# Later outer products, moved pad clearing, and other counts of constant products in a two-layer transformer block

## The edit

The outer products of the linear attention wait for `s_shifted`, which counts VectorE's shifted copies, instead of `s_l_output`, which counts TensorE's output products. The clearing of `stack`'s pad follows the outer products, that of `va` follows the quotients and the first bias, each for the next turn; only the first turn still clears at its start. Of the constant products, one is added ahead of the turning of the router weights, one between the stack transposes, two among the second scores (the first of them behind a wait for the whole query stack), and two between the quotients' transposes; in each layer of the local attention three become one.

```diff
--- before.py
+++ after.py
@@ -546,22 +546,29 @@
             pool.wait_ge(s_setup, SET)
 
 
-            def pair_turn(i):
-
-                xT = xTs[i % 2]
-
-                def of(s, n):
-
-                    return PER_TURN[s.num] * i + n
+            def stack_padded():
 
                 nc.gpsimd.memset(stack[:, :, :, 51:SLOT], 0.0)
 
+            def values_padded(i):
+
                 nc.gpsimd.memset(va[:, :, :, :], 0.0).then_inc(s_padded, 1)
-                pool.wait_ge(s_padded, of(s_padded, 1))
+                pool.wait_ge(s_padded, 2 * i + 1)
                 for e in range(2):
                     last = nc.gpsimd.memset(va[:, :, e, 9 * e + DH:9 * e + DH + 1], 1.0)
                 last.then_inc(s_padded, 1)
 
+            def pair_turn(i):
+
+                xT = xTs[i % 2]
+
+                def of(s, n):
+
+                    return PER_TURN[s.num] * i + n
+
+                if i == 0:
+                    stack_padded()
+                    values_padded(0)
                 pool.wait_ge(s_projection_out, of(s_projection_out, 2))
                 nc.gpsimd.tensor_scalar(kf_min[:, :], flat(kf), 0.0, None, ALU.min).then_inc(s_c_k_min, 1)
                 for l in range(LAYERS):
@@ -581,7 +588,7 @@
                             raw = qk[:, m, :, :].rearrange("p h d -> p (h d)")
                             nc.gpsimd.tensor_tensor(square(m), raw, raw, ALU.mult).then_inc(s_l_squared_pool, 1)
 
-                pool.wait_ge(s_l_output, of(s_l_output, NB * LAYERS))
+                pool.wait_ge(s_shifted, of(s_shifted, 2 * NB * LAYERS))
                 pool.wait_ge(s_c_k_feature, of(s_c_k_feature, 1))
                 for t in range(T):
                     nc.gpsimd.tensor_tensor(
@@ -589,6 +596,8 @@
                         kf[:, t, :].rearrange("p (h a) -> p h a", h=H).unsqueeze(3).to_broadcast([128, H, DH, DH]),
                         vc[:, t, :].rearrange("p (h d) -> p h d", h=H).unsqueeze(2).to_broadcast([128, H, DH, DH]),
                         ALU.mult).then_inc(s_c_outer, 1)
+                if i + 1 < TURNS:
+                    stack_padded()
 
                 pool.wait_ge(s_c_times_q, of(s_c_times_q, 4))
                 p4 = prod[:, 1, :].rearrange("p (a d) -> p a d", d=DH)
@@ -600,6 +609,9 @@
 
                 pool.wait_ge(s_normal, of(s_normal, 5 * NB))
                 nc.gpsimd.tensor_scalar(xT[:, :], xT[:, :], bog[:, :], None, ALU.add).then_inc(s_bias_added, 1)
+                if i + 1 < TURNS:
+                    pool.wait_ge(s_c_quotient, of(s_c_quotient, T))
+                    values_padded(i + 1)
                 pool.wait_ge(s_normal, of(s_normal, 6 * NB))
                 nc.gpsimd.tensor_scalar(xT[:, :], xT[:, :], bdg[:, :], None, ALU.add).then_inc(s_bias_added, 1)
 
@@ -691,6 +703,7 @@
                     context(1, 5, w_a[:, 2, :])
                     if before:
                         before["fill"](2)
+                        kept_awake(1, 0)
                         before["weights_turned"]()
                         kept_awake(4, 0)
                     else:
@@ -712,6 +725,9 @@
                     pe.wait_ge(s_projection_out, of(s_projection_out, 1))
                     kept_awake(3, 6)
                     for t in range(T):
+                        if t == 2:
+                            pe.wait_ge(s_k_stack_out, of(s_k_stack_out, T))
+                            kept_awake(1, 4)
                         if t >= 2:
                             pe.wait_ge(s_q_stack_out, of(s_q_stack_out, t - 1))
                         stack_transposed(1, t, (5, 6)[t % 2])
@@ -801,11 +817,14 @@
                     pe.wait_ge(s_row_parts, 6)
                     pe.wait_ge(s_second_weights, 4 * 16)
                     scores_A(0)
+                    pe.wait_ge(s_q_stack_out, of(s_q_stack_out, T))
+                    kept_awake(1, 6)
                     scores_A(1)
                     pe.wait_ge(s_k_stack_out, of(s_k_stack_out, T))
                     context(2, 7, w_c[:, 1, :])
                     experts(3)
                     scores_A(2)
+                    kept_awake(1, 6)
                     scores_A(3)
                     pe.wait_ge(s_projection_out, of(s_projection_out, 2))
                     context(3, 7, w_c[:, 2, :])
@@ -1041,7 +1060,7 @@
                         hidden(0, 1)
                         output(1)
                         hidden(0, 2)
-                        kept_awake(3, 0)
+                        kept_awake(1, 0)
                         centre_pe(hflat, 1, 1, s_shifted, 2 * NB * l + NB + 2)
                         var_pe(2 + l, 1, 1)
                         contracted(0)
@@ -1083,6 +1102,8 @@
                     kept_awake(3, 7)
                     for b in range(NB):
                         for t in range(TPB * b, TPB * b + TPB):
+                            if t % TPB:
+                                kept_awake(1, 7)
                             pe.wait_ge(s_c_quotient, of(s_c_quotient, t + 1))
                             last = tr(bank[6 * b][:, 128 * t:128 * t + 128], nv[:, t, :], ident)
                         last.then_inc(s_c_quotient_turned, 1)
```

More of the change, by code:

```diff
@@ L546, in _ @@
             pool.wait_ge(s_setup, SET)
+            def stack_padded():
+                nc.gpsimd.memset(stack[:, :, :, 51:SLOT], 0.0)
+            def values_padded(i):
+                nc.gpsimd.memset(va[:, :, :, :], 0.0).then_inc(s_padded, 1)
+                pool.wait_ge(s_padded, 2 * i + 1)
+                for e in range(2):
+                    last = nc.gpsimd.memset(va[:, :, e, 9 * e + DH:9 * e + DH + 1], 1.0)
+                last.then_inc(s_padded, 1)
             def pair_turn(i):
@@ L555, in of @@
                     return PER_TURN[s.num] * i + n
-                nc.gpsimd.memset(stack[:, :, :, 51:SLOT], 0.0)
-                nc.gpsimd.memset(va[:, :, :, :], 0.0).then_inc(s_padded, 1)
-                pool.wait_ge(s_padded, of(s_padded, 1))
-                for e in range(2):
-                    last = nc.gpsimd.memset(va[:, :, e, 9 * e + DH:9 * e + DH + 1], 1.0)
-                last.then_inc(s_padded, 1)
+                if i == 0:
+                    stack_padded()
+                    values_padded(0)
                 pool.wait_ge(s_projection_out, of(s_projection_out, 2))
```

## The program it belongs to

```python
for l in range(DEPTH):                       # local attention and feed-forward, DEPTH = 2
    x = _layer(x, wqkv[l], q_scale[l], k_scale[l], wo[l], ln_g[l], ln_b[l], w1[l], b1[l], w2[l], b2[l])
...
# in _layer, behind the attention
x = x + o @ wo
h = shift_token(x)                           # half of the features comes from the token before
h = (h - mu) / jnp.sqrt(var + 1e-05) * lg + lb
...
# linear attention, a step for each token
Si = Si + jnp.einsum('bhd,bhk->bhdk', k, v)  # the outer products, 8 x 8 in each of 16 heads
Zi = Zi + k
num = jnp.einsum('bhd,bhkd->bhk', q, Si)
Vi = num / (q * Zi + EPS_CAUSAL)             # the quotient
...
x = x + jnp.tanh(g_xattn[0]) * _L0_xattn_ref(_layernorm(x), ctx, ctx, Wq, Wk, Wv)
x = x + jnp.tanh(g_ffn[0]) * _L0_ffn_ref(_layernorm(x), ...)
x = x + jnp.tanh(g_xattn[1]) * _L1_xattn_ref(_layernorm(x), ctx, ctx, ...)
x = x + jnp.tanh(g_ffn[1]) * _L1_ffn_ref(_layernorm(x), ...)   # router, top 8 of 32 experts
```

## Baseline

| what | value |
|---|---|
| median of 3 runs | 1287.26 us (1285.71 to 1287.83) |
| the profiled execution's own time | 1279.74 us |
| its span in the trace | 1277.9 us |
| TensorE (PE) busy | 1069.2 us, 84% |
| VectorE busy | 763.8 us, 60% |
| ScalarE (ACT) busy | 544.3 us, 43% |
| GpSimd busy | 229.5 us, 18% |
| chain that ended last | PE 60%, DVE 26%, ACT 9%, issue 4% |
| granted TensorE clock, one turn: 541 to 580 us | 1.00 in every stretch |
| 580 to 584, 584 to 588 us | 0.52, 0.63 |
| 588 to 616 us | 1.00 in every stretch |
| 616 to 620, 620 to 624, 624 to 628 us | 0.71, 0.86, 0.57 |

### Profiler output for the unedited kernel

The page is one execution under the profiler, slowest core; times in us unless marked ns, Lnnn a source line. Parts: engine busy times, 40 slices in busy tenths (PEclk is TensorE's granted clock), DMA queues, the critical chain, the costliest instruction groups (busy, mean ns, idle before and its releaser), DMA issues.

```text
span 1277.9 us, 17657 instructions
## 1 busy us (share of the span) xinstructions
PE 1069.2 (84%) x6708; PEld 618.6 (48%) x6708; DVE 763.8 (60%) x1569; ACT 544.3 (43%) x1060; POOL 229.5 (18%) x248
## 2 busy tenths in 40 slices
PE   4888888877998898887799888887789888888788
PEld 3445646543343564654343465564534346466422
DVE  3847384466856738455775655735567564663566
ACT  3464354433444355434253446342525344535221
POOL 3014041220003205031000412321100040322100
PEclk9899999988999999998899999999989999999889
DMA  8120000001221000000012000000111200000021
GB/s 240 33 35 1 1 1 1 1 1 36 60 54 30 1 2 1 1 1 29 24 52 50 25 1 1 2 1 0 35 34 51 42 1 1 1 1 1 1 91 51
DMA packets 60868, 31.72 MB, mean 25 GB/s; under 512 B 38189, under 2 KB 51184, under 8 KB 60784
## 3 DMA queue, kind: packets, MB, share of 16 engines
q1 hardware_dynamic: 59684, 30.42, 8.9%
q10 hardware_dynamic: 972, 0.16, 0.1%
q0 software_dynamic: 128, 0.01, 0.0%
HBM read 28.02 MB, written 2.36 MB: 24 GB/s over the span
## 4 chain that ended last, share of the span: by engine, by line
PE 60%; DVE 26%; ACT 9%; issue 4%; ACTq 0%; DMA 0%; DVEq 0%
PE bank L1122 4%; PE bank L1129 4%; PE bank L952 4%; PE bank L852 4%; PE bank L1025 3%; PE bank L938 3%; PE bank L1133 3%; PE bank L912 3%; PE bank L773 2%; PE bank L983 2%; DVE mx L1737 2%; PE bank L953 2%; PE bank L631 2%; PE bank L671 2%; DVE mx L1608 2%
## 5 line engine op out<-in xcount | busy, mean ns | idle before, releaser
L573 POOL TENSOR_TENSOR arena<-arena,rot 128x256 f32<-128x256 f32 x64 | 52.5, 821 | 594.8 <-ACT arena L1325 594.8
L671 PE MATMUL bank<-cf 128*128 128x512 f32 x208 | 99.9, 604 | 0.0
L1928 DVE SCALAR_TENSOR_TENSOR arena<-bank,vcol,wb 128x512 f32<-128x512 f32 x64 | 48.1, 751 | 82.1 <-ACT arena L1450 55.3
L852 PE MATMUL bank<-w_qkv,hT 128*128 128x512 f32 x192 | 88.7, 601 | 7.8 <-DVE hT L1634 5.1
L1277 ACT ACTIVATE PT<-bank 128x512 f32<-128x512 f32 x128 | 69.5, 595 | 59.0 <-PE bank L758 58.8
L1450 ACT ACTIVATE arena<-bank,vhalf 128x512 f32<-128x512 f32 (+1 forms) x68 | 46.7, 687 | 103.7 <-PE bank L1122 103.7
L1608 DVE TENSOR_REDUCE mx<-bank 128x2 f32<-128x512 f32 x128 | 81.5, 684 | 8.2 <-PE bank L730 8.1
L1129 PE MATMUL bank<-nT,w_u 128*128 128x512 f32 x128 | 74.5, 666 | 4.2 <-DVE arena L1942 4.2
L1382 ACT ACTIVATE PT<-bank 128x320 f32<-128x320 f32 x128 | 48.8, 433 | 64.9 <-PE bank L938 64.9
L1122 PE MATMUL bank<-nT,w_g 128*128 128x512 f32 x128 | 73.7, 659 | 0.0
L1737 DVE TENSOR_REDUCE mx<-bank 128x2 f32<-128x384 f32 (+1 forms) x96 | 53.2, 597 | 33.8 <-PE bank L912 33.8
(11 more groups left out here) (231 smaller groups left out, 2226.8 us busy)
## 6 DMA issues: line engine op xcount, KB each, us to landing
wb<-w_dram SPq DMA_DIRECT2D x128, 128.0 KB, 2.9
w_qkv<-in_L_ffn_wqkv SPq DMA_DIRECT2D x2, 768.0 KB
x_tok<-in_x SPq DMA_DIRECT2D x4, 256.0 KB, 3.0
c_tok<-in_ctx SPq DMA_DIRECT2D x4, 256.0 KB, 3.8
order_dram<-att SPq DMA_DIRECT2D x16, 64.0 KB, 4.1
x_tok<-order_dram SPq DMA_DIRECT2D x8, 128.0 KB, 2.2
out<-o_out SPq DMA_DIRECT2D x4, 256.0 KB, 2.3
w<-in_L_ffn_w SPq DMA_DIRECT2D x2, 341.0 KB
```

The lines of the kernel that those rows point to most:

```text
L573: nc.gpsimd.tensor_tensor(qk_s[:, m, :, 0:h2], qk[:, m, :, h2:LD], tab[:, :, 0:h2].to_broadcast([128, LH, h2]), ALU.mult)
L671: mm(bank[to][:, :], mean, cf[:, 0:512], start=True, stop=True)
L852: mm(bank[proj[n % 6]][:, :], hT[:, :, :].rearrange("p b n -> p (b n)")[:, 128 * t:128 * t + 128], w_qkv[:, l, INNER * part:INNER * part + ...
```

## Forecast, written ahead of the run

It took TensorE's own dummies and VectorE's waits for GpSimd to bound the changed steps: 17.4 us in local attention, 3.2 at the router and 2.5 from other products, 23 in all, gave 1264 us, range 1256 to 1271.

## Measured

Faster: a run takes 2.3% less time than it did.

The changed kernel takes 1256.7 us (median of 4 runs, 1255.42 to 1259.84), the kernel before 1286.49 us beside it. The ratio is 0.9772, with a 95% interval of 0.9751 to 0.9792: faster, by 29.8 us. The profiled executions took 1257.01 and 1279.74 us, so the two traces show 22.7 us of it; the other executions of the kernel before ran at a lower mean clock (0.963 in the median of 34 in later rounds) than the profiled one (0.970).

A forecast was written before the change was run, and what follows sets the result against it.

The forecast's parts named there:

- Fewer constant products in layer 0: Local attention, layer 0: one constant product in place of three brings the second half's centring 1.72 us forward, in four turns.
- Later outer products, with fewer constant products, in layer 1: Local attention, layer 1: outer products behind the copies, tokens ready about 3.1 us sooner, centring gains 2.63 in four turns.
- Moved clearing: VectorE's first router operation, freed of the value pad's clearing: 1.47 us in three turns, about 0.4 each taken back, 3.2 net.
- The other added products: Output product, input transposes, first expert products, second scores: mostly fill TensorE waits and keep its clock up, 2.5 us together, uncertain.
- The feared drop of the clock in the feed-forward: Feed-forward products of both layers: fewer dummies lower the clock, their 4.2 us double, 34 us lost; slower given chance 0.02.
- the forecast's slower case of 1301 us: Strongest way to a slower time: 34 us lost in both layers' feed-forward against 20.6 gained; chance of slower 0.02.

The follow-up runs named there:

- the short delay: Changed kernel with three constant products instead of one in layer 0 of the first turn only, a single delay of 1.72 us: 1260.06 us, ratio 0.9821.

## Afterwards

### Why the prediction was right in its direction and its time, and wrong in two of its steps

The forecast was 1264 us, between 1256 and 1271; measured were 1256.7 us against 1286.5, with a ratio of 0.9772 (0.9751 to 0.9792). About 12 of the 28 us between the median spans come from shorter waits. The larger part, some 16 us, is the rest, and goes with TensorE's clock: the time lost to the lower clock (span times one minus the mean granted clock) fell from 47 to 21 us. Two constant products added in each turn between the quotients' transposes are the main cause: without them alone the changed kernel took 17.6 us more, and 46 us were lost to the lower clock again. They do it only together with the rest of the change.

- **Fewer constant products in layer 0, 1.72 us a turn.** Right. TensorE's own three products stood in front of the centring; with one, the centring came 1.72 us sooner in each of four turns, 6.9 us.
- **Later outer products, with fewer constant products, in layer 1: 2.63 us a turn, 10.5 in all.** The stall of the copies and its end were read rightly: 1.69 and 1.95 us became 0.28 and 0.29, and the next steps came 2.74 us sooner. The step that failed is that the outer products would then be harmless because they end before TensorE needs them. They run for 7.7 us beside VectorE's other work, and hold up the scale-and-shift of the normalised tokens from 0.41 to 1.87 us. TensorE's wait there grew from 1.05 to 2.51 us, and in three of four turns the products behind it ran partly at half clock, another 1.68 us. Of the 10.5 us, 0.1 were left in this layer. With the outer products placed yet one step later the scale-and-shift took 0.41 us again, and the stream addition behind it 1.74 us in place of 0.48: the stall moved once more. The clearing that was moved behind the outer products can add to it: with layer 1's three constant products back, the scale-and-shift took 2.79 us in the turns with the clearing and 2.06 in the one without.
- **Moved clearing, 1.47 us in three turns.** Right: the router's first operation takes 0.23 us in all turns, 4.4 us gained, and 1.1 were given back by the product ahead of the router weights, as forecast.
- **The other added products, 2.5 us.** Mis-sized, and the largest error. Taking all six out of the changed kernel cost 20.6 us (1277.3 us), and taking out only the two between the quotients 17.6 (1274.3 us). They keep the clock up from the quotients to the router: without them it fell there in every one of four turns, before the change and in both of these kernels; with them in one turn of four. That holds for the changed kernel: with its outer products early again, and these products in place, the clock fell there in three turns of four. So their worth is not theirs alone. Added to the kernel before they brought 1282.2 us, a ratio of 0.9986 (0.9963 to 1.001), and the clock fell in that stage in all four turns again. The rest of the change without them has a ratio of 0.9944. The two parts give some 3 and 7 us apart and 30 together.
- **The feared drop of the clock in the feed-forward.** It came, in layer 1 and in three turns of four, at 1.7 us each, in place of the 4.2 us in both layers of every turn from which the forecast's slower case of 1301 us was made. It goes with the longer wait, though not each time (the third turn had the wait of 2.51 us and no drop), and not with the missing constant products: with three of them again in layer 1 it came too, and with the outer products one step later, one constant product and a wait of 1.06 us, these products took 2.86 us in all four turns, and the clock fell one step later, behind a wait of 1.91 us.

The waits as such: -6.9 in layer 0, 4 x (-2.74 + 1.46) = -5.1 in layer 1, -4.4 at the router, +1.1, and +0.87 in each turn for the product between the first two second scores (read in the first turn, where no experts run; in the others taken as equal), +3.5: -11.8 us. The spans differ by 28.0 us in the medians (1282.8 and 1254.8), which leaves 16.2 us beside 26 us less lost to the lower clock, 0.62 for each. The profiled pair, with 22.7 us and 17 us less lost, leaves 10.9 us, 0.64 for each. Among executions of one kernel the span grows by 0.44 (34 of the kernel before) to 0.80 (10 of the one with the added products alone) for each us lost, so the 16 us are an estimate. That the total came out near the forecast is thus luck, two errors against each other: some 10 us too much for layer 1, its lower clock counted in, and some 15 too little for the rest of the clock.

Left open: why the drops became fewer only with both parts of the change. Putting the copy stall back into the changed kernel cost 13 us, of which its layer shows 2.7, and the lost time doubled to 41 us; so the shorter waits matter for the clock too. The place in time alone does not explain it: a single delay of 1.7 us kept the lost time at 22 us, and one of 3.4 us at 26. In their traces the one drop between the quotients and the router lay in the second turn and in the fourth, where it was in the third; with one trace each, whether the delay moved it stays open. The clearing at the turn's start was not put back alone, nor were layer 0's constant products in all turns, nor were the other four added products taken out alone.

### What to carry to other kernels

Where an engine seems to hold up another, list all that the moved work will lie under at its new place, not only who reads its result; here 7.8 us of GpSimd work stalled a VectorE operation on the path at each of three places. Count the time lost to the lower clock (span times one minus mean granted clock) for each version beside the waits: here it was the greater part of the result, and it did not add up over the parts of the change. Compare several executions with their clocks before a per cent is put down to an edit.

### What the runs showed of the hardware

- VectorE operations from and to SBUF wait for a running GpSimd operation: copies of 0.29 us took up to 1.95, a scale-and-shift of 0.41 took 1.87 and 2.79, an addition of two SBUF tensors of 0.48 took 1.66 to 1.88, while GpSimd's four products kept their 7.7 to 7.9 us. Operations with one input in PSUM beside them kept their 0.42 and 0.48 us. The Trainium skill, "GPSIMD Engine Reference", Specifications, names contention with VectorE instructions in a 2-port mode or with two SBUF inputs. The addition agrees; the copies and the scale-and-shift have one tensor input each, and agree if they run in such a mode, which no row shows. That the scale-and-shift waits as well was what I had not expected.
- A zero fill by GpSimd holds VectorE up in the same way: the scale-and-shift took 2.79 us where GpSimd's last product and a fill of 0.80 us ran beside it, and 2.06 where the product ran alone.
- The same code at another clock: one execution of the kernel with the outer products a step later took 1269.9 us at 0.971, the other three 1254.8 to 1257.5 at 0.982 or 0.983. One of the short delay took 1270.2 at 0.972, its others 1256.7 to 1261.6 at 0.981 to 0.985.
- Two stages with the same instructions and the same waits, 0.1 us apart in time, ran one at 1.2 and one at 2.4 GHz, in one execution each of two kernels. The Trainium skill, "TensorE: Matmul & The Clock Gate", Part 1, says that the chip watches TensorE's activity in windows that run free of the kernel, so that a change of clock falls differently from run to run; the spread between executions of one kernel in the bullet above agrees with it, and so does this pair.
